# First eviction of an image between the two norm inversions, and image 2's channel statistics one step earlier, in the convolution stage of a convolution, attention and FFN kernel

**Profile.** The page is one execution under the profiler, slowest core; times in us unless marked ns, Lnnn a source line. Parts: engine busy times, 40 slices in busy tenths (PEclk is TensorE's granted clock), DMA queues, the critical chain, the costliest instruction groups (busy, mean ns, idle before and its releaser), DMA issues. The chain is left out here.

```text
span 2653.3 us, 83473 instructions
## 1 busy us (share of the span) xinstructions
PE 2511.7 (95%) x35824; PEld 1308.1 (49%) x35824; DVE 1879.1 (71%) x2393; ACT 1541.6 (58%) x2649; POOL 1493.0 (56%) x1152
## 2 busy tenths in 40 slices
PE   4899889999999999999999999988999999999999
PEld 3555445555555555555555555544444444444444
DVE  6898688898998998898998988986333333333332
ACT  2444246776677677676777766777544445444443
POOL 2566457888887788788788788788111011010110
PEclk9899999999999999999999999999999999999999
DMA  3223142113112131131131131120110010110100
GB/s 122 75 107 143 62 116 60 34 35 106 34 48 93 34 100 45 37 111 39 37 106 34 40 107 42 35 100 3 69 48 24 24 47 24 37 34 24 47 24 24
DMA packets 68546, 154.58 MB, mean 58 GB/s; under 512 B 13553, under 2 KB 17582, under 8 KB 68206
## 3 DMA queue, kind: packets, MB, share of 16 engines
q1 hardware_dynamic: 68206, 149.63, 17.7%
HBM read 60.74 MB, written 37.75 MB: 37 GB/s over the span
## 5 line engine op out<-in xcount | busy, mean ns | idle before, releaser
L1371 DVE TENSOR_REDUCE b_mxp<-b_mx 128x4 f32<-128x2048 f32 x384 | 876.8, 2283 | 90.4 <-PE b_mx L1219 87.5
L1505 ACT ACTIVATE s_stage<-b_st 128x512 f32<-128x512 f32 x864 | 490.3, 598 | 276.0 <-PE b_st L1203 265.4
L1615 POOL TENSOR_TENSOR b_pair<-s_stage 128x512 f32<-128x512 f32 x384 | 504.0, 1332 | 189.3 <-ACT s_stage L1505 188.2
L1203 PE MATMUL b_st<-b_qst,b_kst 97*32 97x256 f16 (+3 forms) x11280 | 562.7, 277 | 18.0 <-ACT b_ex L1505 6.0
L1860 DVE TENSOR_TENSOR c_gs<-c_g,c_gs 128x512 f16<-128x512 f32 x192 | 132.9, 692 | 486.4 <-ACT c_gs L1940 486.4
L1505 ACT ACTIVATE b_ex<-b_st 128x512 f32<-128x512 f32 x672 | 388.6, 598 | 90.4 <-PE b_st L1203 70.9
L1203 PEld LDWEIGHTS b_st<-b_qst,b_kst 97*32 97x32 f16 (+3 forms) x11280 | 249.4, 95 | 331.9 <-ACT s_stage L1505 117.0
L1785 PE MATMUL c_hid<-s_z,c_wi 128*128 128x512 f16 x1728 | 405.8, 380 | 6.5 <-DVE c_wi L1898 6.5
L1800 PE MATMUL c_acc<-c_gs,c_wo 128*128 128x512 f16 x1728 | 404.0, 379 | 0.0
L1615 POOL TENSOR_TENSOR b_pair<-b_ex 128x512 f32<-128x512 f32 x288 | 360.4, 1280 | 1.6 <-ACT b_ex L1505 1.5
L1936 ACT ACTIVATE c_g<-c_hid,c_bias 128x512 f32<-128x512 f32 x192 | 131.4, 685 | 364.1 <-PE c_hid L1785 363.9
(11 more groups left out here) (191 smaller groups left out, 3140.7 us busy)
## 6 DMA issues: line engine op xcount, KB each, us to landing
s_first_x<-after_conv SPq DMA_DIRECT2D x9, 1536.0 KB, 9.8
b_qst<-b_staged0q SPq DMA_DIRECT2D x192, 64.0 KB, 2.0
b_kst<-b_staged0k SPq DMA_DIRECT2D x192, 64.0 KB, 2.0
b_v<-b_vstaged SPq DMA_DIRECT2D x24, 512.0 KB, 3.5
after_attention<-s_first_x SPq DMA_DIRECT2D x8, 1536.0 KB, 6.1
c_x<-after_attention SPq DMA_DIRECT2D x16, 768.0 KB, 5.4
out<-c_ob SPq DMA_DIRECT2D x16, 768.0 KB, 6.6
s_next_x<-after_conv SPq DMA_DIRECT2D x7, 1536.0 KB, 7.7
```

The lines of the kernel that those rows point to most:

```text
L1203: last = nc.tensor.matmul(st[n % NST][c:c + tile, j * QUERIES:(j + 1) * QUERIES], kst[g][0:depth, s, kt * P + c:kt * P + c + tile], qst[g] ...
L1371: nc.vector.reduce_max(mxp[x % 2][:, w // 2, :, w % 2], mx[:, :, :], AX_X).then_inc(mx_taken, 1)
L1505: nc.scalar.activation(ex[u % 2][e][s][:, :], st[n % NST][:, :], ACT.Exp, scale=SCALE).then_inc(exp_ready, 1)
L1615: nc.gpsimd.tensor_tensor(pair[u % 2][s][:, :], ex[u % 2][0][s][:, :], ex[u % 2][1][s][:, :], ALU.add).then_inc(pair_ready, 1)
```

**Old kernel.**

| what | before |
|---|---|
| median of 3 runs | 2652.11 us (2651.7 to 2655.0) |
| the profiled execution, its own time | 2655.09 us |
| its span in the trace | 2653.3 us |
| mean granted TensorE clock, as a share of full speed | 0.984 |
| TensorE busy | 2511.7 us, 95% of the span |
| VectorE busy | 1879.1 us, 71% |
| ScalarE busy | 1541.6 us, 58% |
| GpSimd busy | 1493.0 us, 56% |
| first and last convolution eviction (line 506) start at | 100.1 and 313.9 us |

**Computes.**

```python
def _L0_conv_ref(feature, conv_w, conv_b):           # feature = group norm of x
    norm = sqrt(sum(feature * feature, axis=channels))
    feat_n = feature / maximum(norm, 1e-12)
    feat_pad = pad(feat_n, 3 pixels on each side)
    corr = stack([sum(feat_pad[shifted by (r, c)] * feat_n, axis=channels) for (r, c) in offsets])
    return einsum('bchw,oc->bohw', concat([feature, corr]), conv_w) + conv_b
x = x + conv(_gn(x))
t = tokens(x)
t = t + attention(_ln(t))
t = t + ffn(_ln(t))
```

**Modification.** The channel statistics (`bn_stats`) of image 2 are taken in step -1, behind image 1's aggregation; their aggregation stays in step 0. In the steps that have both an image to evict and an image whose norms are inverted (s = 1 to 6), eviction 0 is issued between the inversion of the first half and that of the second, where it stood behind both.

```diff
                 for h in range(HALVES):
                     nc.vector.bn_stats(bn[:, k, h, :], x[i % NX][:, k, half(h)])
-                if k < KC - 1:
-                    return
+                if k == KC - 1:
+                    aggregate(i)
+
+            def aggregate(i):
                 dve.drain()
                 for k in range(KC):
                     last = nc.vector.bn_aggr(mv[:, k, :], bn[:, k, :, :])
@@
-                if s <= 0:
+                if s < 0:
                     for k in range(KC):
                         statistics(s + 2, k)
+                if s == -1:
+                    dve.wait_ge(mv_ready, 2)
+                    dve.wait_ge(x_loaded[2], dmas(2))
+                    for k in range(KC):
+                        for h in range(HALVES):
+                            nc.vector.bn_stats(bn[:, k, h, :], x[2][:, k, half(h)])
+                if s == 0:
+                    dve.wait_ge(spread, 3 * 2)
+                    aggregate(2)
                 if real(s):
                     keep_shifts(s, 1)
                 if real(s + 2):
                     within_groups(s + 2)
                 if real(s + 1):
                     invert_norms(s + 1, 0)
+                if real(s - 1) and real(s + 1):
+                    evict(s - 1, 0)
+                if real(s + 1):
                     invert_norms(s + 1, 1)
                 if s == n_images - 1:
                     for h in range(HALVES):
                         centre(h)
                     correlation_low(s, p)
                 for n in range(EV):
-                    if real(s - 1):
+                    if real(s - 1) and (n or not real(s + 1)):
                         evict(s - 1, n)
                     beside_last(s, n)
```

**Predicted.** Until step 0 one chain of statistics, average, norms, unit features and correlation sets the time; in full steps the sixth group waits for VectorE. 3.6 + 1.3 = 4.9 us gives 2647.2 us, range 2644.5 to 2650.3.

**Effect.** About level: a run takes 0.14% less time than it did.

| | before | changed |
|---|---|---|
| median of 20 runs each | 2654.46 us | 2650.8 us |
| lowest and highest | 2651.03, 2658.97 us | 2647.53, 2654.81 us |
| the profiled execution, its own time | 2655.09 us | 2654.81 us |
| its span in the trace | 2653.3 us | 2653.0 us |
| first and last convolution eviction start at | 100.1, 313.9 us | 93.9, 310.5 us |

The ratio of the changed kernel to the one before is 0.9986, with a 95% interval of 0.998 to 0.9993. Of 2654.46 us that is 3.7 us less, between 1.9 and 5.3.

What follows compares the result with a forecast made beforehand.

Steps and rivals of the forecast that it cites:

- the first term of the sum: Pipeline filling up to step 0: image 2's statistics leave the chain, so everything behind the average comes about 3.6 us sooner.
- TensorE's wait of 1.29 us for eviction 0: Full steps, before the third convolution group: the wait goes but is not counted, since the sixth group still waits for VectorE.
- the second term: Steps 2 to 6, if they repeat the pattern: moving eviction 0 gains 0.26 us a step, 1.3 us; nothing in step 1.
- VectorE gains only what the eviction fills: Full steps: VectorE's work is the same in another order, so only time filled by the eviction counts, 0.26 us a step.
- the hold of the second inversion's small operation: Step 2: GpSimd was taken to hold this VectorE operation, 0.43 us instead of 0.17; behind the eviction it would start after that.
- the later stages change in nothing else: Stages behind the pipeline start sooner by the summed 4.9 us and are otherwise unchanged.

**Why the prediction was right in its mechanism and wrong in a term.**

The main cause of the outcome is the statistics of image 2. They took 3.65 us of VectorE inside the chain that fills the pipeline, and moved into an idle stretch one step earlier they cost nothing: counted from the first aggregation of the launch, the first correlation of image 1 came 3.56 us sooner with the whole change, and 3.58 us sooner when it was measured again. With the statistics moved alone the kernel took 2653.2 us beside 2656.1 us before, and with the eviction moved alone 2656.1 us. The measured gain of the whole change, 3.7 us (1.9 to 5.3), agrees with this term alone; it also agrees with the 2.65 us of lead that its trace had left at the last eviction, and the times cannot tell the two apart.

Right: the first term of the sum, 3.6 us for the statistics, and that all of it lasts: with the statistics moved alone the lead was still whole at the last eviction. The prediction also held that TensorE's wait of 1.29 us for eviction 0 would be worth nothing, since the sixth convolution group waits for VectorE anyway. That is what happened: the wait ahead of the third group went, a weight load then waited 0.97 us ahead of the fourth, and the wait ahead of the sixth grew from 0.37 to 0.80 us. Moving another eviction forward as well pushed all of it to the sixth group (1.34 us) and made an ordinary step 0.13 us longer.

Wrong: the second term, a gain of 0.26 us from the moved eviction in each of steps 2 to 6, 1.3 us in all. In the traces the moved eviction cost 0.6 to 1.1 us instead. The step of the argument that failed was that "VectorE gains only what the eviction fills", that is, that nothing else would change beside the hold of the second inversion's small operation. That hold did go in step 2 (0.43 to 0.17 us). But an ordinary step became only 0.10 us shorter, because the eviction had been filling another gap where it stood before: the unit features read what the last transpose writes, and start 0.74 us after it, where the eviction between them could start 0.64 us after it. Another 0.03 us went where the second inversion's small operation now starts 0.73 us after its transpose instead of 0.70. Step 1, which had no hold to win back, became 0.13 us longer, the sum of these two; in step 6 the small operation was not set free at all (0.76 us instead of 0.42), and the step won nothing (32.36 us both times). That the wait for the transpose's output is the reason for the 0.10 us is read from the rows; no run varied it by itself.

The Trainium skill, in "VectorE: DVE Perf Modes", section "The DRAIN you can't avoid", says of eight copies in a row that a semaphore after each "costs nothing extra here". The trace compares something else, a following operation that reads what the one before it wrote with one that does not, and finds 0.10 us between them; it neither confirms nor contradicts the page.

What the prediction missed altogether is that the new place gives VectorE a wait it did not have. Eviction 0 needs the first convolution group, and the second inversion now stands behind that eviction. When TensorE's granted clock was 0.53 of 2.4 GHz during that group, its nine matmuls took 3.91 us instead of 2.11, VectorE stood 1.07 us, and the step took 31.92 us instead of 30.83. A step grew by over half a microsecond with such a wait once in each of the four profiled executions with the moved eviction: 1.07 and 1.16 us in step 3 with the whole change, 0.69 us in step 2 with the eviction alone, and 0.46 us in step 1 with a second eviction moved as well. In the kernel before, the same group was nearly as slow in step 3 (clock 0.57) and cost nothing. Neither a low clock nor a wait is enough by itself: with the eviction alone the first group ran at 0.70 to 0.73 in steps 3 to 5 and these steps kept their length, and in step 6 of the whole change VectorE waited 1.04 us at a clock of 1.00 and the step was no longer than before. What sets the step in which the clock falls was not found. Over the six steps the eviction lost 0.6 us alone and 0.9 to 1.1 us in the two traces of the whole change, by comparison with the order of before; the times cannot show it, since it is smaller than their intervals.

The range of 2644.5 to 2650.3 us missed the median of 2650.8 us by half a microsecond. It was set from a median of 2652.1 us, of three runs of the kernel before; over 20 runs that median is 2654.5 us. So of the 3.6 us between the forecast 2647.2 us and the measured median, some 2.4 come from the base and 1.2 from the sum. Taken as a difference the forecast of 4.9 us lies inside the measured 1.9 to 5.3, but that does not bear out its second term, which the traces show with the other sign. That the later stages change in nothing else is consistent with the whole change measured again, where attention took 1489.5 us, and before 1489.6; the 1493.0 us of the changed kernel's first profile did not come back.

**What to carry to other kernels.**

While a software pipeline fills there is one chain; work that sits in it only because the code is written there, and whose input is already loaded, can be worth nearly its full duration when it moves into an idle stretch (here 3.56 of 3.65 us). In the full steps a wait of one engine for another is worth nothing by itself: ask which engine's list ends last in the step, and whether that list becomes shorter. An independent operation between two dependent ones may be paying for itself; and one that needs another engine's result, moved ahead, ties everything behind it to that engine's slow cases and not only to its usual one.

**What the runs showed of the hardware.**

A VectorE operation on 16 elements a partition took 0.17 us in step 1 of the kernel before, while GpSimd ran nothing, and 1.44 us in step 2 of both kernels (126.49 to 127.93 us before), when it ended as one of GpSimd's subtractions did. The Trainium skill states in "GPSIMD Engine Reference", section "Key points", that GpSimd shares its SBUF interfaces with VectorE, with contention for VectorE instructions in a 2-port mode or with two SBUF inputs. The 1.44 against 0.17 us is consistent with that, but it rests on ends that coincide; no run changed GpSimd's work, and none shows in which mode this operation ran.

TensorE's clock fell to 0.50 of 2.4 GHz, its level of 1.2 GHz, at different places of the same program from one execution to the next. In step 3 of the changed kernel it was 1.00 up to 149 us and 0.50 from 150 us on; what TensorE did around that was fourteen matmuls of one column (1.70 us from 146.68), two of 512 columns (1.10 us from 148.24) and a wait of 0.94 us. The first convolution group of step 3 had the low clock in the kernel before and in both profiles of the whole change, at 0.53 to 0.57, and ran at 1.00 with the statistics alone. Its cost depends on who waits: nothing for that group in the kernel before, and 1.07 to 1.16 us with an eviction placed to need it at once.
